# Mask products in five of eight superchunks of the MLP pass of a graph network, on two PSUM banks

## What was changed

In pass 1 the fourth set of rows comes from a mask product in superchunks 0, 2, 4, 5 and 6 of each unit, where it was 0, 2, 4 and 6. Its masks rotate over three tiles, where there were two, and its products over banks 7 and 3, where there was bank 7 alone. Bank 3 was one of two banks that took the scans turned back in pass 1; with `SINGLE_BACK` those all go to bank 2, and each waits until the one before has been copied out. `made`, `stored` and `load_mask` follow the tables: the masks of superchunk 5 are made and written to DRAM in pass 1 and read in pass 2, where they were made and written in pass 2. Pass 2 makes one mask per unit, where it made two, and the number of masks stored over the program stays 245.

```diff
-BY_PRODUCT = {1: (0, 2, 4, 6), 2: (0, 1, 2, 4, 5, 6), 3: (0, 2, 4, 5, 6), 4: (0, 2, 4, 5, 6)}
-TILES = {1: (0, 1, 0, 1), 2: (0, 1, 2, 0, 1, 2), 3: (0, 1, 2, 0, 1), 4: (0, 1, 2, 0, 1)}
-BANKS = {1: ((7, 0), (7, 0), (7, 0), (7, 0)), 2: ((6, 0), (7, 0), (6, 0), (7, 0), (6, 0), (7, 0)),
+BY_PRODUCT = {1: (0, 2, 4, 5, 6), 2: (0, 1, 2, 4, 5, 6), 3: (0, 2, 4, 5, 6), 4: (0, 2, 4, 5, 6)}
+TILES = {1: (0, 1, 2, 0, 1), 2: (0, 1, 2, 0, 1, 2), 3: (0, 1, 2, 0, 1), 4: (0, 1, 2, 0, 1)}
+BANKS = {1: ((7, 0), (3, 0), (7, 0), (3, 0), (7, 0)), 2: ((6, 0), (7, 0), (6, 0), (7, 0), (6, 0), (7, 0)),
          3: ((6, 0), (7, 0), (6, 0), (7, 0), (6, 0)), 4: ((6, 0), (7, 0), (6, 0), (7, 0), (6, 0))}
 LOAD_AHEAD = {2: 4, 3: 7, 4: 7}
 TYPED = (3, 4)
-SINGLE_BACK = False
+SINGLE_BACK = True
```

## The computation

```python
edge_index = jnp.stack([src, dst])
h = relu(layernorm(x)); x = x + L0_gcn(h, src, dst, ...)
h = relu(layernorm(x)); x = x + L1_edge_mlp(h, edge_index, W1, b1, W2, b2)
h = relu(layernorm(x)); x = x + L2_mean(h, edge_weight, ...)
h = relu(layernorm(x)); x = x + L3_typed(h, edge_index, edge_type, ...)   # two passes

# L1_edge_mlp
xi, xj = x[dst], x[src]
h = relu(concatenate([xi, xj - xi], -1) @ W1 + b1)
h = relu(h @ W2 + b2)
out = segment_max(h, dst)
```

## The kernel as it stood

| what | value |
|---|---|
| median of three runs | 8385.47 us (8382.34 to 8390.72) |
| profiled execution, its own time | 8382.97 us |
| profiled execution, span | 8381.2 us |
| busy over the span: TensorE (PE), VectorE (DVE), GpSimd (POOL) | 6868.8, 5536.9, 5697.9 us |
| granted TensorE clock, mean | 0.96 |
| gathers from the node table (L911), passes 1 and 2 | 2640 of mean 987 ns |
| mask stores to DRAM | 245 of 320 KB |
| mask loads from DRAM | 686 of 320 KB |

### Profiler output for the unedited kernel

The page is one execution under the profiler, slowest core; times in us unless marked ns, Lnnn a source line. Parts: engine busy times, 40 slices in busy tenths (PEclk is TensorE's granted clock), DMA queues, the critical chain, the costliest instruction groups (busy, mean ns, idle before and its releaser), DMA issues. The chain is left out here.

```text
span 8381.2 us, 176484 instructions
## 1 busy us (share of the span) xinstructions
PE 6868.8 (82%) x51048; PEld 4996.3 (60%) x51048; DVE 5536.9 (66%) x10388; ACT 1881.6 (22%) x4847; POOL 5697.9 (68%) x5699
## 2 busy tenths in 40 slices
PE   4788867778778738988888789999998699999995
PEld 3677745555555526666666456666666366666663
DVE  9999976666666665555555466666666476666664
ACT  0577723333333310000000211111111211111110
POOL 2212267777777767777777677777777677777777
PEclk9999979999999969999999899999999899999998
DMA  4400026555555524444444434444444344444443
GB/s 184 175 16 16 14 82 152 153 151 152 151 152 150 153 63 136 136 133 130 129 132 130 133 108 125 119 123 120 119 120 118 117 127 122 119 120 121 120 121 85
DMA packets 798777, 1011.06 MB, mean 121 GB/s; under 512 B 354371, under 2 KB 392131, under 8 KB 795812
## 3 DMA queue, kind: packets, MB, share of 16 engines
q1 hardware_dynamic: 502038, 606.66, 23.9%
q0 software_dynamic: 182464, 194.54, 12.8%
q10 hardware_dynamic: 114198, 208.88, 6.6%
HBM read 624.18 MB, written 385.31 MB: 120 GB/s over the span
## 5 line engine op out<-in xcount | busy, mean ns | idle before, releaser
L911 POOL DMA_INDIRECT gat<-node_table,idx x2640 | 2605.9, 987 | 840.7 <-issue 749.1
L911 POOL DMA_INDIRECT gat<-typed_table,idx x2640 | 2572.5, 974 | 868.9 <-issue 747.8
L1955 PE MATMUL ps<-big 128*128 128x320 bf16 x14700 | 2268.9, 306 | 158.6 <-DVE big L1421 106.7
L1955 PE MATMUL ps<-shared,big 128*128 128x320 bf16 x14700 | 2082.3, 300 | 254.1 <-DVE big L1441 199.7
L1955 PEld LDWEIGHTS ps<-shared,big 128*128 128x128 bf16 x14700 | 1426.7, 98 | 931.2 <-DVE big L1441 286.8
L1955 PEld LDWEIGHTS ps<-big 128*128 128x128 bf16 x14700 | 1455.3, 100 | 750.6 <-DVE big L1421 135.5
L1009 ACT COPY dmp<-ps 128x256 f32<-128x256 f32 x1568 | 580.4, 370 | 2576.6 <-PE ps L1973 2555.9
L2019 PE MATMUL ps<-ident,gat 128*128 128x128 f32 x3136 | 619.3, 280 | 483.4 <-DMA gat<-node_table,idx 241.6
L1434 DVE SCALAR_TENSOR_TENSOR picked_nodes<-node_ids,nodes_in_groups,ps 128x320 f32<-128x320 f32 x980 | 529.3, 540 | 672.7 <-PE ps L1955 433.2
L1558 DVE TENSOR_TENSOR_SCAN scn<-flags,scn,ps 128x256 f32<-128x256 bf16 x1176 | 872.7, 742 | 149.0 <-PE ps L2019 147.1
L2019 PEld LDWEIGHTS ps<-ident,gat 128*128 128x128 f32 x3136 | 391.8, 142 | 718.8 <-issue 697.7
(11 more groups left out here) (314 smaller groups left out, 7455.1 us busy)
## 6 DMA issues: line engine op xcount, KB each, us to landing
big<-node_masks SPq DMA_DIRECT2D x686, 320.0 KB
scan_rows<-dmp ACTq DMA_DIRECT2D x784, 256.0 KB
flags<-keep_and_type_rows SPq DMA_DIRECT2D x784, 128.0 KB
node_masks<-big SPq DMA_DIRECT2D x245, 320.0 KB, 2.2
spread_table<-tsl SPq DMA_DIRECT2D x101, 576.0 KB
shared<-spread_table SPq DMA_DIRECT2D x196, 288.0 KB
gat<-node_table,idx POOLq DMA_INDIRECT x2640
gat<-typed_table,idx POOLq DMA_INDIRECT x2640
```

Of the source, the lines that this page charges most:

```text
L911: nc.gpsimd.indirect_dma_start(gat[:, k, g // ST, g % ST, :], None, table[:, :], bass.IndirectOffsetOnAxis(ap=idx[:, k, g:g + 1], axis=0)) ...
L1955: last = nc.tensor.matmul(product_bank(q, n), by[:, tile_of(q, n), a, :], rows[:, t, a, :, :].rearrange("p d b -> p (d b)"), start=a == 0 ...
```

## A guess before measuring

GpSimd's issue of gathers was taken to bound pass 1: 49 gathers fewer at 1.30 us save 64 us, less some 6 us for jitter, with nothing from pass 2. Forecast 8327 us, range 8316 to 8366 us.

## On the chip

Run time went down by 0.58%.

The changed kernel takes 8334.5 us (median of four runs, 8333.39 to 8337.08) against 8384.96 us for the kernel before on the same chip: a ratio of 0.9942, 95% interval 0.9928 to 0.9956, so about 50 us or 0.6% faster. The profiled execution spans 8332.9 us, where it spanned 8381.2 us. The 48.3 us between the two lie almost wholly in two passes, measured from the first gather (L911) to the end of the last. Measured so, pass 1 of the kernel before runs from 1185 to 2965 us and pass 2 from 3055 to 4710 us. The stretches outside the passes took some 4 us more in the changed kernel.

What follows compares the result with a forecast made beforehand.

Steps and rivals of the forecast that it cites:

- What bounds pass 1: Pass 1: GpSimd's issue of gathers sets the pace, 1.30 us a gather, 36.4 us for a unit of 28.
- The term that was mis-sized: Pass 1: one gather fewer in each of 49 units saves 49 x 1.30 = 64 us.
- jitter: Pass 1: TensorE busy 96% of a unit leaves little for jitter, so some 6 us are taken off the gain.
- has room: Pass 1: VectorE, at 23.6 us of a unit, can take one more mask (0.82 us) and one pick.
- one mask less there moves nothing: Pass 2: gathers fill the stretch at 1.27 us apiece, so one VectorE mask less changes nothing.
- TensorE's room: Pass 1: one more product (4.9 us) brings TensorE from 28.7 to 33.6 us a unit, under the gathers' 35.1 us.
- The single bank for scans: Pass 1: it costs little, because the copy out comes before the next turn; no size given.
- strongest way to a slower end: Pass 1: TensorE sets the pace, a unit needs 36.9 us, time about 8410 us; chance of any slower result 0.07.

## Looking back

### Why the prediction came out where it did

The forecast was 8327 us, within 8316 to 8366; measured were 8334.5 us, so the time lies in the range. The main cause was forecast: a gather less per unit in a pass that GpSimd's issue of gathers paces. Two effects were not, and they partly cancel: behind VectorE's instructions gathers stood longer in pass 1 and less in pass 2.

- **What bounds pass 1.** It was said that GpSimd's issue of gathers sets the pace and that each gather left out is worth its issue time. The runs show this outright: with the 49 gathers put back into a tile that nothing reads, and all else of the change kept, pass 1 grew by 62.4 us and the kernel took 1.0012 of the time before, where the change takes 0.9942. That 49 gathers fewer are issued is the main cause of the 50 us.
- **The term that was mis-sized.** The sum took 1.30 us per gather as fixed: 49 x 1.30 = 64 us, less 6 us for jitter of TensorE. The 1.30 us is 0.952 us of undisturbed gather, 0.305 us of gap, and a mean of 0.043 us that gathers were held behind VectorE. (A gather that begins while VectorE makes a mask, or scans values with two operands in SBUF, does not end until 0.74 us or more after that instruction; one under a mask took 1.42 us in place of 0.95.) The first two went with the gathers, 61.6 us. The held time did not stay: over pass 1 it rose from 59.2 to 76.7 us, so that pass 1 gave 43.7 us and not 58. The rise is more than the scatter of one execution: of the kernels that scan values in SBUF, the four with five products in a unit show 76.7 to 79.0 us in their profiles, the two with four products 50.9 and 59.2 us. It was also argued that VectorE "has room" at 23.6 us of a unit; by busy time it has, but two of its instructions hold GpSimd's gathers while they run, and room does not show that. The 6 us taken off for jitter stood for something that did not occur: in pass 1 GpSimd stood 0.1 us beyond its usual gaps.
- **Pass 2.** It was said that one mask less there moves nothing. It moved 5.9 us: a mask that is not made does not hold a gather. With that mask made and stored again in pass 2, its gathers took 6.8 us more. Over all profiles, the gathers of pass 2 took 1653.4 to 1657.0 us in the four kernels that make two masks per unit there, and 1644.4 to 1649.9 us in the four that make one. The 6 us gained here by an effect that was ruled out offset a part of the shortfall in pass 1. So it is in part luck that the forecast came within 8 us: it needed the 6 us off for jitter and this gain to make up for the holds.
- **TensorE's room.** The products were said to fit into the time that TensorE spent waiting for rows, and they did: that wait fell from 54.4 to 9.4 us in 400 us. It was forecast that TensorE would then be busy 96% of a unit; it was busy 526.76 of 600 us, 88%. A product cost less, 259.8/(1691/30) = 4.6 us and not 4.9, while the granted clock of the stretch rose from 0.95 to 0.99 of full speed.
- **The banks.** The single bank for scans was forecast to cost little; in the kernel before, the new banks without the fifth product gave 1.0001 of its time, and neither there nor in the changed kernel does the trace show TensorE waiting in pass 1 for the copy out of that bank. The prediction did not name what the second product bank is for. With five products on one bank the kernel took 1.0025 of the time before: TensorE waited 19.8 us in 400 us for picks, and GpSimd stood 45.3 us of pass 1 beyond its usual gaps. That is the case that the prediction called its strongest way to a slower end, TensorE setting the pace, with 25 us more than before; it came to about 22 us more, but by other parts. A unit was forecast as 33.6 us of work, 2.1 of waits for masks and 1.2 for rows; measured were about 30.6 us of work, 3.3 for masks, 1.8 for picks and next to none for rows. The second bank is what keeps the change out of this case.
- **The stores.** The fifth mask written to DRAM costs pass 1 nothing that shows: with that mask not written there, its gathers took 1736.5 us against 1735.8.

What stays open is why the holds moved from masks to scans under the change. It may be that the engines settle into a pattern within a unit, from which it follows which VectorE instruction a gather starts under; no run here set or showed such a pattern. Taking one of the two kinds of holds away, by moving the scan's values to PSUM, raised the other: in the kernel before, the masks' part rose from 39.6 to 61.7 us.

### What to carry to other kernels

Where an engine issues one instruction after another and fills a stretch with them and a constant gap, that instruction and its gap are what one of them costs. Leave one out, do its work on engines that wait, and make sure that the added work does not stop the issuing engine. A split of an instruction's mean into its undisturbed median and a tail, with the instruction of the other engine that ran at its start, tells which part of the mean goes with an instruction that is left out. The tail need not go: here it grew. Give work that is moved to an engine without much slack its own buffer: the same five products on one product bank lost the whole gain (1.0025 of the time before).

### What the runs showed of the hardware

An indirect DMA's issue on GpSimd, which reads its row numbers from SBUF, is held until the end of a VectorE instruction with two SBUF operands that was running when it began: 190 of 244 gathers under the scan of two SBUF operands (L1558) took over 20 ns more than the undisturbed 952 ns, and 0 of 142 and 0 of 114 under the same scan with one operand moved to PSUM. In pass 1 of the changed kernel 277 gathers took over 1000 ns, and 275 of them ended 0.74 to 0.84 us after a mask (L1421) or such a scan did. The Trainium skill, "SBUF — State Buffer", section "Who interferes with whom", says that a VectorE instruction with two SBUF inputs contends with a GpSimd instruction that reads SBUF, and one with at most one SBUF input, outside the two-port modes, does not. For gathers that begin under such an instruction the traces agree, masks and scans alike. In the other order neither was lengthened: in 1300 to 2850 us of the changed kernel the 182 gathers during which a mask began took the undisturbed 952 ns on average, and those masks 819 ns, where the 36 others took 814 ns.

TensorE's granted clock fell after a long wait in the place that was timed. In the kernel before, TensorE stood 3.6 us for rows until 2221.6 us. The granted clock was 0.50, the lower of its two levels (1.2 GHz), from 2221.6 to 2224.0 us, and 1.00, the upper one (2.4 GHz), from 2205 to 2217 and from 2226 to 2236 us. The first twelve matmuls of a product took 2.92 us from 2222.5 us, where twelve took 1.80 us ten microseconds earlier. Over 1800 to 2400 us the mean granted clock was 0.94 to 0.97 in the three kernels with four products, in which TensorE waited 53 to 58 us for rows between 2000 and 2400 us; 0.99 in the changed kernel, with 9.4 us; and 1.00 with five products on one bank, where it waited for no rows in those 400 us.
